# Relation sums of a four-layer graph network: node tiles in an order ranked on the chip, rows gathered once for each visit of a block to a tile, and each tile's basis product in one step of its own

**Trace summary.** How to read it: one execution, slowest core, us unless ns; L and a number is a source line. 1 busy time by engine, 2 the same in 40 slices (tenths; PEclk the granted TensorE clock), 3 DMA queues, 4 the chain that set the end, 5 groups by cost and what they waited for, 6 DMA issues and landing times. The chain is left out here.

```text
span 2003.5 us, 30502 instructions
## 1 busy us (share of the span) xinstructions
PE 1568.2 (78%) x8780; PEld 1269.5 (63%) x8780; DVE 1265.1 (63%) x3688; ACT 699.5 (35%) x1576; POOL 1079.5 (54%) x1102
## 2 busy tenths in 40 slices
PE   1876668787777999999964566675658999977997
PEld 1444346555555777777754466575657999965776
DVE  7887888888888411212267767777785565555335
ACT  2010246667652322222224643333333222122221
POOL 0777777777750677777742077777777545000000
PEclk9887678988988899999977878888898999998999
DMA  5333334444433222332352655445456665301001
GB/s 172 88 89 106 90 110 122 130 126 129 127 86 85 45 68 80 79 103 79 86 180 34 197 158 157 145 147 163 145 169 200 207 207 195 118 1 48 1 4 61
DMA packets 165051, 227.12 MB, mean 113 GB/s; under 512 B 35764, under 2 KB 124118, under 8 KB 162070
## 3 DMA queue, kind: packets, MB, share of 16 engines
q0 software_dynamic: 47392, 105.58, 19.2%
q1 hardware_dynamic: 112864, 114.68, 17.9%
q10 hardware_dynamic: 4630, 4.90, 0.7%
HBM read 172.48 MB, written 105.03 MB: 139 GB/s over the span
## 5 line engine op out<-in xcount | busy, mean ns | idle before, releaser
L474 POOL DMA_INDIRECT edge_rows<-xn_table,edge_source x391 | 376.5, 963 | 263.3 <-issue 117.8
L474 POOL DMA_INDIRECT shared_space<-xn_table,edge_source x391 | 403.0, 1031 | 181.7 <-issue 106.5
L2136 PE MATMUL part<-coef,held 128*128 128x128 f32 x2368 | 347.2, 302 | 155.4 <-ACT held L2122 122.1
L2136 PEld LDWEIGHTS part<-coef,held 128*128 128x128 f32 x2368 | 336.8, 216 | 174.3 <-issue 133.3
L2177 DVE SCALAR_TENSOR_TENSOR window_sums<-window_sums,fine_keep,part 128x256 f32 x592 | 281.5, 475 | 190.7 <-PE part L2136 183.3
L773 PE MATMUL part<-shared_space,hot 128*128 x832 | 278.1, 474 | 98.4 <-DVE shared_space L1163 83.7
L2122 ACT ACTIVATE held<-edge_rows 128x256 f32 x592 | 195.7, 403 | 389.0 <-POOLq L467 224.1
L1501 POOL DMA_INDIRECT gall<-attention_table,attention_source x256 | 246.6, 963 | 86.5 <-issue 61.3
L773 PEld LDWEIGHTS part<-shared_space,hot 128*128 128x128 f32 x832 | 168.9, 228 | 159.8 <-issue 139.4
L1163 DVE TENSOR_TENSOR shared_space<-shared_space,part 128x257 f32 x416 | 174.6, 420 | 68.9 <-DVE shared_space L1163 39.8
L2162 DVE SCALAR_TENSOR_TENSOR coef<-iota,fine_target,slot_coefs 128x128 f32<-128x128 f32 x592 | 203.4, 345 | 6.8 <-PEq L1294 6.8
(11 more groups left out here) (468 smaller groups left out, 1925.4 us busy)
## 6 DMA issues: line engine op xcount, KB each, us to landing
basis_sums<-window_sums SPq DMA_DIRECT2D x74, 1024.0 KB
z<-basis_sums SPq DMA_DIRECT2D x21, 1024.0 KB, 5.3
expert_rows<-ys SPq DMA_DIRECT2D x20, 640.0 KB, 3.5
shared_space<-expert_rows SPq DMA_DIRECT2D x25, 512.0 KB, 6.0
W<-in_L_ffn_W SPq DMA_DIRECT2D x20, 512.0 KB, 4.8
gall<-attention_digits SPq DMA_DIRECT2D x32, 256.0 KB, 3.4
shared_space<-xn_table,edge_source POOLq DMA_INDIRECT x391
edge_rows<-xn_table,edge_source POOLq DMA_INDIRECT x391
```

The source lines that it names most:

```text
L474: pool.indirect_dma_start(rows[:, b % ring, 0:D], None, table, bass.IndirectOffsetOnAxis(ap=esrc[:, b:b + 1].bitcast(U32), axis=0)).then_i ...
L2136: mm = nc.tensor.matmul(part[n][:, c * P:(c + 1) * P], held[n][:, c * P:(c + 1) * P], coef[n][:, :, :].rearrange("p b w -> p (b w)"), star ...
```

**Timings so far.**

| | before |
|---|---|
| runs, us | 2002.2, 2005.3, 2000.92 |
| the profiled execution, us | 2005.26 |
| its span, first to last instruction, us | 2003.5 |
| instructions | 30502 |
| PE busy | 1568.2 us (78%) |
| DVE busy | 1265.1 us (63%) |
| POOL busy | 1079.5 us (54%) |
| ACT busy | 699.5 us (35%) |
| granted TensorE clock, mean | 0.90 |

**Reference program.**

```
x = x + L0_gnn(layernorm(x), src, dst, weight, bias)
x = x + L0_ffn(layernorm(x), ...)
weight = einsum('rb,bio->rio', w_comp, bases)          # 32 relations, 8 bases of 256x256
xw     = einsum('ni,rio->nro', layernorm(x), weight)
x = x + relu(segment_sum(xw[src, rel_type] * norm, dst))   # 50000 edges, sorted by dst
x = x + L1_ffn(layernorm(x), ...)                       # top 2 of 8 experts
```

**Modification.**

- The chip now counts for each tile how many blocks touch it (its visits), and ranks the 24 full tiles by that, fewest first; the last, short tile stays last. The slots of the relation sums follow that order.
- A block that touches two tiles has two visits, and its rows are gathered for each: 416 gathers (`VISITS`) in place of 391. `gather_blocks` takes its sources from a new table `visit_source`.
- With fewest visits first, the first t + 1 tiles have at most (t + 1) / 24 of the 582 slots of the full tiles. So `FLUSHED` is a list: 3, 6, 9, ... 66 for ranks 0 to 21. The product of rank t runs whole in step `FLUSHED[t]` + 4, still two matmuls to each slot, and DVE adds it in the step after.
- 22 tiles are done so; 3 stay in SBUF for the third update.
- Tiles are met by rank, nodes by number: X and the output are addressed with registers loaded from a table `node_tile` (DVE and SP), and the output leaves in 25 DMAs in place of 5.
- The tables cost new work in the ten counting steps of the neighbour sums. DVE ranks and lays out the tiles in step 1, selects visits in step 2, sizes them in step 4 and chooses slots for them in step 5 (this `choose` stood ahead of the first step). PE brings targets, relations, norms and windows of the visits into their order in steps 2 and 3, the sources in step 4, and makes the five fine words whole in steps 5 to 9, where it made half a word in each of steps 0 to 9.

```
+VISITS, VC = KA, EC * P
...
-    for g in range(BLOCK_GROUPS):
+    for g in range(groups):
         if g >= BEFORE:
             await_group(g - BEFORE)
         release(g)
-        for b in range(g * GROUP, g * GROUP + group_size(g)):
+        for b in range(g * GROUP, g * GROUP + size(g)):
             pool.indirect_dma_start(rows[:, b % ring, 0:D], None, table,
-                                    bass.IndirectOffsetOnAxis(ap=esrc[:, b:b + 1].bitcast(U32), axis=0)
+                                    bass.IndirectOffsetOnAxis(ap=sources[:, b:b + 1].bitcast(U32), axis=0)
                                     ).then_inc(flights[g % FLIGHT], 16)
...
+            def visit_rows(j):
+                if j == 0:
+                    pe.wait_ge(visits_asked, SELECTED)
+                if j >= 2:
+                    pe.wait_ge(rows_copied, j - 1)
+                bank = (equal_ps, few_ps)[j % 2]
+                for lo, width, of in ((0, P, lambda o: edges.dst[:, o, :]), (P, P, lambda o: edges.rel[:, o, :]),
+                                      (2 * P, P, lambda o: edges.norm[:, o, :]), (3 * P, 2, lambda o: bounds[:, 1, 0:2, o])):
+                    for o in range(EC):
+                        mm = nc.tensor.matmul(bank[:, lo:lo + width], visit[:, o, j * P:(j + 1) * P], of(o), start=(o == 0), stop=(o == EC - 1))
+                mm.then_inc(words_ready, 1)
...
+            def visit_sources():
+                pe.wait_ge(rows_copied, EC - 1)
+                for o in range(EC):
+                    mm = nc.tensor.matmul(equal_ps[:, 0:VISITS], edges.src[:, o, :], visit[:, o, 0:VISITS], start=(o == 0), stop=(o == EC - 1))
+                mm.then_inc(words_ready, 1)
+
+            def visits_started():
+                pe.wait_ge(visits_asked, COUNTED_V)
+                sums_before(few_ps, size).then_inc(visits_told, 1)
...
+            def visit_tables(h):
+
+                if h == 0:
+                    tiles_counted()
+                if h == 1:
+                    visits_ranked()
+                if h in (2, 3):
+                    visit_rows((h - 2) * 2)
+                    visit_rows((h - 2) * 2 + 1)
+                if h == 4:
+                    visit_sources()
+                    visits_started()
+                if h >= 5:
+                    fine_words(h - 5)
...
+            def rank_tiles():
+                dve.wait_ge(visits_told, TILES_TOLD)
+                begun, held_by, key = by_tile[:, 0, :], by_tile[:, 1, :], by_tile[:, 2, :]
+                link(V.tensor_copy(picked[:, 0:2, :], few_ps[:, 0:2 * NT].rearrange("p (n t) -> p n t", n=2)))
+                link.note(V.tensor_copy(begun, picked[:, 0, :]))
+                link(V.tensor_tensor(held_by, picked[:, 1, :], picked[:, 0, :], ALU.subtract))
+                link(V.scalar_tensor_tensor(key, held_by, float(STEP * STEP), edges.slot_iota[:, 0:NT], ALU.mult, ALU.add))
+                link(V.tensor_scalar(by_tile[:, 2, LAST:NT], by_tile[:, 2, LAST:NT], 1e6, None, ALU.add))
+                link(V.tensor_tensor(picked[:, :, :], by_tile[:, :, :], ident[:, 0:NT].unsqueeze(1).to_broadcast([P, 3, NT]), ALU.mult))
+                link(V.tensor_reduce(of_tile[:, 0:3], picked[:, :, :], AX.X, ALU.add))
+                link.note(V.tensor_reduce(visits[:, 0:1], held_by, AX.X, ALU.add))
+                link(V.tensor_scalar(before_it[:, 0, :], key, of_tile[:, 2:3], None, ALU.is_lt))
+                link(V.tensor_tensor(before_it[:, 1, :], before_it[:, 0, :], held_by, ALU.mult))
+                link(V.tensor_reduce(of_tile[:, 3:5], before_it[:, :, :], AX.X, ALU.add))
...
+            def select_visits():
+                dve.wait_ge(visits_told, VISITS_TOLD)
+                link.note(V.tensor_tensor(in_tile[:, 0:VC], equal_ps[:, 0:VC], edges.slot_iota[:, 0:VC], ALU.add))
+                link.note(V.tensor_copy(visit_tile[:, :, :], few_ps[:, P:P + 2 * EC].rearrange("p (j n) -> p j n", n=2)))
+                link.note(V.tensor_copy(fine.node_tile[:, :], few_ps[0:1, 2 * P:2 * P + NT]))
+                link.wait()
+                for j in range(EC):
+                    link.note(V.tensor_scalar(visit[:, j, :], in_tile[:, 0:VC], edges.number[:, j:j + 1], None, ALU.is_equal))
+                link.wait()
+                dve.sem_inc(visits_asked, 1)
...
+            def choose_visits():
+                dve.wait_ge(visits_told, STARTS_TOLD)
+                starts = few_ps[:, 0:EC]
+                link.note(V.tensor_tensor(first[:, 1, :], starts, edges.past_start[:, :], ALU.add))
+                link.note(V.tensor_tensor(near[:, :], visit_ends[:, :, 0], starts, ALU.subtract))
+                link(V.tensor_tensor(last[:, 1, :], starts, size[:, :], ALU.add))
+                link.note(V.tensor_tensor(last[:, 1, :], last[:, 1, :], edges.past_end[:, :], ALU.add))
+                link.note(V.tensor_tensor(shift[:, 1, :], near[:, :], visit_tile[:, :, 1], ALU.add))
+                link(V.tensor_scalar(offset[:, 1, :], near[:, :], float(WIN), None, ALU.mult))
+                for j in range(EC):
+                    link.note(V.tensor_copy(spread[:, j, :], shift[:, 1, j:j + 1].to_broadcast([P, P])))
+                choose(1, KT, moved[1])
...
             def counting(h):
 
-                if h in (2, 4, 6):
-                    (window_targets, window_groups, window_blocks)[h // 2 - 1]()
+                if h == 1:
+                    rank_tiles()
+                    lay_out_tiles()
+                if h >= 2 and h != 3 and h < 9:
+                    {2: select_visits, 4: size_visits, 5: choose_visits, 6: window_targets, 7: window_groups, 8: window_blocks}[h]()
                 for k in range(PER_STEP):
                     c = h * PER_STEP + k + 2
                     digits_of(c, c % 2)
+                    if h == 7:
+                        next(windows_placed)
                     yield
-                if h in (4, 5):
-                    for _ in range(6 - h):
-                        next(windows_placed)
-                if h == 7:
+                if h == 9:
                     window_landings()
                 yield
...
-FLUSHED = (EB + WT - 1) // STEP
-MIXED = range(0, NT - ZT)
-ASKED, USED, TAKEN = FLUSHED + 1, FLUSHED + 4, FLUSHED + 5
-assert WT == STEP and USED + len(MIXED) <= KT // STEP
...
+SLOTS = EB + NT - 2 + (NT - 1) * (WT - 1)
+FLUSHED = [SLOTS * (t + 1) // (NT - 1) // STEP for t in range(NT - 1)]
+PER_PRODUCT = 1
+MIXED = range(0, NT - 3)
+ASKED, USED, TAKEN = 1, 4, 4 + PER_PRODUCT
+assert WT == STEP and FLUSHED[MIXED[-1]] + TAKEN < KT // STEP and all(b - a >= PER_PRODUCT for a, b in zip(FLUSHED, FLUSHED[1:]))
...
+def mixed_at(i, after):
+
+    return next((t for t in MIXED if FLUSHED[t] + after == i), None)
+
+
+def tiles_of_nodes(nc, eng, fine, lo, hi):
+
+    return [ds(t, 1) for t in registers(nc, eng, fine.node_tile[0:1, lo:hi], 0, NT - 1 if hi == NT else LAST - 1)]
...
             def read_back(t):
-                for i in (FLUSHED + t - 1, FLUSHED + t):
+                for i in (FLUSHED[t] - 1, FLUSHED[t]):
...
-            told = spent_before(nc, pool, fine.spent, LEAD_T, KT // TOLD)
...
-            gather_blocks(nc, pool, common, 1, esrc, table, rows, RING_T, release)
+            past = [16 * sum(group_size(g) for g in range(n, BLOCK_GROUPS, FLIGHT)) for n in range(FLIGHT)]
+            gather_blocks(nc, pool, common, past, VISITS, fine.visited, table, rows, RING_T, release)
...
-                t = mixed_at(i, USED)
-                if t is not None:
+                for half in range(PER_PRODUCT):
+                    t = mixed_at(i - half, USED)
+                    if t is None:
+                        continue
...
-                    for o in range(q * K // STEP, (q + 1) * K // STEP):
+                    for o in range(q * K // (PER_PRODUCT * STEP), (q + 1) * K // (PER_PRODUCT * STEP)):
...
             def step(i):
                 at = registers(nc, dve, fine.place[0:1, i * STEP:(i + 1) * STEP], 0, ZT * WT - 1)
+                t = mixed_at(i, TAKEN)
+                if t is not None:
+                    of, = tiles_of_nodes(nc, dve, fine, t, t + 1)
...
+            def updated(t, of):
                 dve.wait_ge(z_ready, t + 1)
-                V.scalar_tensor_tensor(X[:, t, :], z_ps[:, t % 2, :], 0.0, X[:, t, :], ALU.max, ALU.add).then_inc(z_added, 1)
-
-            def measured(t):
+                nodes = X[:, of, :].rearrange("p o d -> p (o d)")
+                V.scalar_tensor_tensor(nodes, z_ps[:, t % 2, :], 0.0, nodes, ALU.max, ALU.add).then_inc(z_added, 1)
...
-        GROUPS_Z = [MIXED, range(NT - ZT, NT)]
-        SUMS = [range(0, 11), range(11, NT - ZT), range(NT - ZT, NT)]
+        HELD = NT - len(MIXED)
+        GROUPS_Z = [MIXED, range(NT - HELD, NT)]
+        SUMS = [range(0, 11), range(11, NT - HELD), range(NT - HELD, NT)]
...
             for lo, hi in zip(cuts, cuts[1:]):
-                sp.wait_ge(out_ready, hi)
```

(5 more changed lines are left out.)

317 lines of the change are left out of this document (196 added, 121 removed).

**Predicted.** Gathers were taken to bound the relation sums and DVE the neighbour sums; 27 - 52 - 5 = -30 us, from 2002.2 to 1972 us (1975 for a profiled execution). The range was 1948 to 1998 us.

**After the run.** Change in run time: -1.3%.

| | before | changed |
|---|---|---|
| first comparison, median (runs), us | 2003.75 (4) | 1978.74 (4; 1973.39 to 1983.41) |
| second comparison, median (runs), us | 2007.28 (19) | 1976.43 (4; 1975.1 to 1980.67) |
| ratio, first comparison | | 0.9867, 95% interval 0.9845 to 0.9889 |
| ratio, second comparison | | 0.9871, 95% interval 0.9851 to 0.989 |
| profiled execution, us; its span | 2005.26; 2003.5 | 1975.4; 1973.6 |

The change makes the kernel 1.3% faster, 22 to 31 us in the first comparison. The forecast was 1972 us in a range of 1948 to 1998, so its direction and range hold, and its number is 7 us low. Between the two profiled executions the gain is 29.9 us, and nearly all of it comes from where the forecast put it.

A forecast was written before the change was run, and what follows sets the result against it.

The forecast's parts named there:

- The limit of the relation sums: Relation sums: gathers bound the whole stage, 543 us plus 15 at the end, 558 in place of 610, minus 52.
- a product's lag of 3.2 us: Relation sums: PE falls 3.2 us behind per product and recovers; rival that it is not absorbed: 2042 us, chance 0.07.
- The 25 more gathers: Relation sums: the added gathers cost 33 us, paid in full because POOL is the limit; included in the 543.
- DVE's 0.66 us a slot: Relation sums: DVE needs 0.66 us a slot, 5.3 us a step, and is never the limit.
- Gathers get slower: Rival in the relation sums: at 1.36 to 1.42 us a gather the kernel takes 1995 to 2019 us; chance 0.10.
- The clock of the relation sums: Rival: PE becomes the limit below a granted clock of 0.82; at 0.75 the kernel takes 2024 us; chance 0.05.
- The neighbour sums: Neighbour sums: plus 27 us, from 16 of DVE work and 15 of PE blocks less 4; bounds 10 and 42.
- The 4 us to come off: Neighbour sums: with DVE later, PE no longer waits for gathers at the end of the counting, about 4 us less.
- PE's lead of four slots: Counting steps 5 to 9: this lead covers PE's whole words of 4.6 us each, which stay hidden.
- DVE the limit one for one: Neighbour sums: DVE is the limit to the stage's end; any delay of DVE in a counting step delays the end equally.
- The third update: Third update: minus 5 us, one plain product of 6.7 us less, 29 us to its last product; bounds 2 and 8.
- the rival with hidden table work: Counting steps: DVE's idle time hides table work, the front costs 10 us, kernel 1952 us or below; chance 0.12.

The follow-up runs named there:

- few_products: Changed kernel with fourteen of the sixteen matmuls of each tile's product in the relation sums left out; 1979.03 us, ratio to before 0.9846.
- two_steps: Changed kernel with each product of the relation sums spread over two steps, one matmul to each slot; 1979.94 us, ratio to before 0.9851.
- lead24: Changed kernel with GpSimd allowed to gather 24 blocks ahead of ACT's copies in the relation sums, not 16; 1981.06 us, ratio to before 0.9857.
- spread: Changed kernel with PE's table products cut up and placed elsewhere within their own counting steps; 1976.66 us, against 1976.43 for the changed kernel.
- pe_double: Changed kernel with PE making the visits' rows (steps 2 and 3) and the sources (step 4) twice; 1996.73 us.
- tables_spread: Changed kernel with PE's table products moved to other steps, such as windows and targets together in step 2; 1981.55 us, ratio to before 0.987.

**Why the prediction was right, point by point.**

- **The limit of the relation sums: right.** Gathers bound the whole stage, at 1.303 us for a forecast 1.306, and a product's lag of 3.2 us is absorbed. `few_products`, `two_steps` and `lead24` each took away one thing that would have mattered in a rival, and the stage stayed at 558 to 564 us. Its two terms, 543 and 15, came out as 542.2 (540.9 and the last gather's 1.3) and 16.6, since 22 slots and not 18 were still to be added when the last gather began. The 25 more gathers "paid in full" at 33 us was not measured by itself.
- **DVE's 0.66 us a slot: right for plain steps** (5.5 us in many). In the steps that add a tile to X it is 6.4 us, which the catching up had to bear as well; it did not matter.
- **Gathers get slower: did not happen.** A gather was busy 964 ns, against 963, beside 22 reads of 1 MB and with the DMA share up from 0.51 to 0.61. Its pitch by the timeline is POOL's own: 0.95 busy and 0.30 us between. The Trainium skill's rule that I weighed there ("DMA: Bandwidth & Descriptors", on arbitration) is about the transfers; POOL's waits for them were 5.6 us in the stage, so they did not reach the pace.
- **The clock of the relation sums: right.** 0.93, far from the 0.82 at which PE would be the limit. It lies a little nearer the 0.98 of the second half before than the 0.86 of the first, where the prediction had it nearer the first. With less PE work it was 0.84 (`few_products`): the pauses cost clock, and the cost fell into slack.
- **The neighbour sums: the sum near (23.5 for 27), its parts only roughly.** DVE's share was +16 and its busy time in the counting steps rose by 15.1. PE's blocks were to bring 15 and brought 25.3 - 15.1 = 10.2. The 4 us to come off were PE's wait for a gather, which stood behind the counting steps (at 176.94, above). It is gone, and the rest of the neighbour sums fell by only 1.8. So a term 5 us too large and one 2 us too large offset each other in part, and it was luck that the counting steps alone came out near 27. The price of 0.5 us for a matmul of two columns was wrong: 0.20 each. The row that I took it from the earlier trace rows was of two matmuls behind 13.8 us of idle time. Steps 2 and 3, which were to stick out by 5 and 6 us, and step 4, by 4, grew by 5.1, 3.2 and, against step 3 before (the moved work of step 4 aside), about 2.
- **What hides PE's blocks is "PE's lead of four slots": the part of the mechanism that failed.** The cover is not a lead that a block must fit under; it is the slack of the whole step, DVE's 9.3 us less PE's 5.4 (its 7.5 in the last counting step before, less 2.1 for the half word). `spread` cut the blocks and gained nothing; `pe_double` added 16.8 us of busy time to steps 2 to 4, and 17.1 arrived. `tables_spread` took work out of steps 3 and 4, and they fell to DVE's pace.
- **DVE the limit one for one: right in direction, and more than one for one.** 18.4 us of copies cost 25.8; DVE's waits for PE grew by the 7 us between, beside a granted clock of 0.83 for 0.89. In steps 2 to 4, where `pe_double` arrived in full, PE sets the pace too: each engine waits for the other.
- **The third update: right**, 29.2 us for 29, and the small things cost 0.9.
- **The number.** 1972 was 2002.2 - 30, from a median of three runs "3 us below" the profiled execution. That distance was chance: in later comparisons the kernel before had medians of 2006.6 to 2008.6 us in 9 to 19 runs, above its profiled 2005.26. The forecast of the profiled execution itself, 1975, met 1975.4. And the changed kernel's own runs spread over 10 us. What the profiles show of that is the clock in step 2, the length of step 5 and the gathers' gaps.
- **Slips in the sums.** 24 matmuls at 0.24 us and 8 at 0.5 are 9.8 us and not 9.6; the earlier trace rows give 107.7 - 0.6 - 102.5 = 4.6 us of cover and not 4.8; the rival with hidden table work takes 55 where the term is 52, so its 1952 would be 1955. None changes the forecast by more than 0.4 us.
